# Cross attention 0 of a two-layer decoder: a looped schedule replaced by an unrolled one, with work moved between engines

**Profiler page.** The page is one execution under the profiler, slowest core; times in us unless marked ns, Lnnn a source line. Parts: engine busy times, 40 slices in busy tenths (PEclk is TensorE's granted clock), DMA queues, the critical chain, the costliest instruction groups (busy, mean ns, idle before and its releaser), DMA issues. The chain is left out here.

```text
span 3227.9 us, 40008 instructions
## 1 busy us (share of the span) xinstructions
PE 2812.8 (87%) x15460; PEld 1676.6 (52%) x15460; DVE 1735.4 (54%) x2867; ACT 1024.8 (32%) x1328; POOL 500.1 (15%) x606
## 2 busy tenths in 40 slices
PE   7999976775798899699989999599999699996999
PEld 3444434443222322266668887355555577774655
DVE  5777766775888888433111111477776354542232
ACT  2444432332455555312112222144444122121110
POOL 2232222222111210000400000210100111210000
PEclk9999998988899999899989999799999799998999
DMA  6252411001011111210145553543422100000000
GB/s 97 34 67 34 50 25 46 23 23 38 32 34 49 49 36 34 75 59 14 52 136 182 183 191 127 78 52 46 55 33 23 56 2 1 2 0 30 19 13 20
DMA packets 152287, 171.11 MB, mean 53 GB/s; under 512 B 25020, under 2 KB 138812, under 8 KB 152124
## 3 DMA queue, kind: packets, MB, share of 16 engines
q1 hardware_dynamic: 147160, 154.56, 21.0%
q0 software_dynamic: 4992, 14.69, 1.5%
HBM read 88.70 MB, written 25.17 MB: 35 GB/s over the span
## 5 line engine op out<-in xcount | busy, mean ns | idle before, releaser
L884 DVE TENSOR_REDUCE a1Mx<-ps 128x2 f32<-128x1024 f32 x256 | 306.2, 1215 | 32.2 <-PE ps L718 29.0
L803 ACT ACTIVATE a1Pt<-ps 128x1024 f32<-128x1024 f32 x256 | 257.3, 1022 | 200.8 <-PE ps L696 200.2
L884 DVE TENSOR_REDUCE a2Mx<-ps 128x4 f32<-128x512 f32 (+2 forms) x192 | 196.7, 1041 | 52.1 <-PE ps L678 51.9
L884 DVE TENSOR_REDUCE a0Mx<-ps 128x4 f32<-128x512 f32 (+2 forms) x192 | 196.7, 1041 | 47.4 <-PE ps L678 46.0
L803 ACT ACTIVATE a0Pt<-ps 128x1024 f32<-128x1024 f32 (+1 forms) x192 | 164.0, 880 | 161.6 <-PE ps L701 160.0
L803 ACT ACTIVATE a2Pt<-ps 128x1024 f32<-128x1024 f32 (+1 forms) x192 | 164.1, 880 | 160.8 <-PE ps L678 160.8
L2038 PE MATMUL ps<-e_w,e_hT 128*128 128x256 f32 x768 | 172.2, 382 | 12.3 <-ACT e_hT L2065 12.3
L2065 ACT ACTIVATE e_hT<-ps,e_b 128x256 f32<-128x256 f32 x192 | 80.6, 471 | 301.4 <-PE ps L2029 301.4
L2029 PE MATMUL ps<-e_xsT,e_w 128*128 128x256 f32 x768 | 172.2, 383 | 2.5 <-DMA e_w<-L_ffn_W 2.5
L678 PE MATMUL ps<-mask_q,identb 128*128 128x128 bf16 (+2 forms) x704 | 174.2, 248 | 0.0
L2038 PEld LDWEIGHTS ps<-e_w,e_hT 128*128 128x128 f32 x768 | 143.9, 190 | 36.7 <-ACT e_hT L2065 18.1
(11 more groups left out here) (283 smaller groups left out, 5211.5 us busy)
## 6 DMA issues: line engine op xcount, KB each, us to landing
e_w<-L_ffn_W SPq DMA_DIRECT2D x48, 1024.0 KB, 7.5
a0Q<-a0parts SPq DMA_DIRECT2D x64, 128.0 KB, 4.1
a0K<-a0parts SPq DMA_DIRECT2D x64, 128.0 KB, 5.6
a1Q<-a1parts SPq DMA_DIRECT2D x128, 64.0 KB, 2.6
a1K<-a1parts SPq DMA_DIRECT2D x128, 64.0 KB, 2.6
a2Q<-a2parts SPq DMA_DIRECT2D x64, 128.0 KB, 3.9
a2K<-a2parts SPq DMA_DIRECT2D x64, 128.0 KB, 5.7
sorted_rows<-x0zeros SPq DMA_DIRECT2D x8, 768.0 KB, 3.6
```

The source lines that it names most:

```text
L803: nc.scalar.activation(to[:, hs[0]:hs[-1] + 1, 0:w], unit_view(bank, len(hs), w), ACT.Exp, scale=1.0 / math.sqrt(HD)).then_inc(A["exp_done ...
L884: nc.vector.reduce_max(cols, unit_view(bank, len(hs), w), AX.X).then_inc(A["max_done"], 1)
```

**Starting point.**

| What | us |
|---|---|
| median of the timed runs | 3234.2 |
| the profiled execution's own time | 3229.53 |
| its span in the profile | 3227.9 |
| TensorE busy (PE) | 2812.8 (87%) |
| VectorE busy (DVE) | 1735.4 (54%) |
| ScalarE busy (ACT) | 1024.8 (32%) |
| GpSimd busy (POOL) | 500.1 (15%) |

**Task.**

```python
x = x + _L0_attn_ref(_layernorm(x), ...)
x = x + _L0_xattn_ref(_layernorm(x), ctx_1024, ctx_1024, Wq, bq, Wk, bk, Wv, bv, We, be)
...
def _L0_xattn_ref(Q, K, V, Wq, bq, Wk, bk, Wv, bv, We, be):
    q = (Q @ Wq + bq).reshape(B, L, H, E)
    k = (K @ Wk + bk).reshape(B, S, H, E)
    v = (V @ Wv + bv).reshape(B, S, H, E)
    scores = jnp.einsum('blhe,bshe->bhls', q, k)
    A = jax.nn.softmax(scale * scores, axis=-1)
    out = jnp.einsum('bhls,bshd->blhd', A, v).reshape(B, L, H * E)
    return out @ We + be
```

**Change tried.** The loop and its three stages are replaced by one list of steps for all 32 query tiles, which every engine goes through unrolled. Scores alternate between PSUM units 0 and 1; all other steps alternate between units 2 and 3. The transposes of a tile come three tiles after its scores, the value product and the output later still, and the steps of the next batch are spread over the four tiles. ScalarE normalises the rows (with the negated mean times rstd from GpSimd as its bias), GpSimd adds the output bias to x. The values' mask is gone: VectorE writes only the two blocks that aren't zero, into buffers zeroed once. Two context buffers take the place of one, the probabilities have one buffer instead of two, the output weights are waited for apart, and the new semaphores are cleared at the end.

```diff
+                shared = {"at": 0}
+                def side(kind, *arg):
+                    step(kind, *arg, unit_no=2 + shared["at"] % 2)
+                    shared["at"] += 1
+                def plan():
...
+                    for n in range(4 * B + 10):
+                        b, t = n // 4, n % 4
+                        if b < B:
+                            step("scores", b, t, unit_no=n % 2)
+                        if b < B and t == 1 and b + 2 < B:
+                            step("stats", b + 2)
+                        if t == 3 and 0 <= b - 1 < B:
+                            side("mix", b - 1)
+                        if 0 <= n - 3 < 4 * B:
+                            side("turn", (n - 3) // 4, (n - 3) % 4)
+                        if b + 1 < B:
+                            if t == 0:
+                                side("rows", b + 1)
+                            elif t == 1:
+                                side("queries", b + 1)
+                            elif t == 2:
+                                side("context", b + 1)
+                                side("keys", b + 1)
+                                if b + 2 < B:
+                                    step("ctx_load", b + 2)
+                                    step("apply", b + 2)
+                            else:
+                                side("values", b + 1)
+                        if t == 0 and 0 <= b - 2 < B:
+                            side("out", b - 2)
...
 # GpSimd
+                            if kind == "stats":
+                                pool.wait_ge(C["stats_ready"], n)
+                                link(nc.gpsimd.tensor_scalar_add(var_eps[:], mv[:, :, 1], EPS))
+                                link(nc.gpsimd.tensor_tensor(out=rstd[:], in0=var_eps[:], in1=half_neg[:], op=ALU.pow))
+                                link(nc.gpsimd.tensor_tensor(out=neg_mean[:], in0=mv[:, :, 0], in1=rstd[:], op=ALU.mult))
+                                nc.gpsimd.tensor_scalar(neg_mean[:], neg_mean[:], -1.0, 1.0, ALU.mult, ALU.mult)\
+                                    .then_inc(C["rstd_ready"], 1)
+                            elif kind == "apply":
...
+                                pool.wait_ge(C["xn_ready"], n * QT)
+                                rows = x_row(b).rearrange("p (t d) -> p t d", d=D)
+                                nc.gpsimd.tensor_tensor(out=rows, in0=rows,
+                                                        in1=bo[:].rearrange("p (o d) -> p o d", o=1).broadcast_to([P, QT, D]),
+                                                        op=ALU.add).then_inc(C["bias_done"], 1)
+                            elif kind == "scores":
+                                pool.wait_ge(C["rs_ready"], n)
+                                nc.gpsimd.tensor_tensor(out=Pq[:, t, :, :], in0=Pq[:, t, :, :],
+                                    in1=rs[:, t, :].rearrange("p (h o) -> p h o", o=1).broadcast_to([P, H, SC]),
+                                    op=ALU.mult).then_inc(C["p_done"], 1)
...
 # TensorE
+                        def take(u, sem, n):
+                            if u in reader:
+                                pe.wait_ge(*reader[u])
+                            reader[u] = (sem, n)
...
+                            elif kind == "keys":
...
+                                pe.wait_ge(C["ctxT_done"], n)
+                                take(u, C["k_done"], n)
...
+                            elif kind == "scores":
...
+                                take(u, C["shift_done"], n)
...
 # ScalarE
+                        def exp_of(n):
+                            t = (n - 1) % 4
+                            act.wait_ge(C["shift_done"], n)
+                            rows = Pq[:, t, :, :].rearrange("p h s -> p (h s)")
+                            nc.scalar.activation(rows, rows, ACT.Exp, scale=1.0 / math.sqrt(HD)).then_inc(C["xexp_done"], 1)
+                        waiting = []
+                        for kind, arg, n, u in steps:
+                            if kind == "scores":
+                                waiting.append(n)
+                                if n <= 3:
+                                    exp_of(waiting.pop())
+                            elif kind == "apply":
+                                act.wait_ge(C["rstd_ready"], n)
...
+                                for t in range(QT):
+                                    nc.scalar.activation(xn[:, t, :], x_tile(b, t), ACT.Identity, bias=neg_mean[:, t:t + 1],
+                                                         scale=rstd[:, t:t + 1]).then_inc(C["xn_ready"], 1)
+                            elif kind == "context":
+                                act.wait_ge(C["ctxT_ready"], n)
+                                nc.scalar.activation(ctxT[:].rearrange("p k n -> p (k n)"), unit(u)[:, 0:DC * P], ACT.Copy).then_inc(C["ctxT_done"], 1)
...
+                            elif kind == "turn":
+                                act.wait_ge(C["pT_ready"], n)
+                                nc.scalar.activation(PT[:, :, t * P:(t + 1) * P], unit(u).rearrange("p (c n) -> p c n", n=P),
+                                                     ACT.Copy).then_inc(C["pT_done"], 1)
+                                if waiting:
+                                    exp_of(waiting.pop())
...
 # VectorE
+                            elif kind == "scores":
+                                dve.wait_ge(C["s_ready"], n)
+                                link(nc.vector.reduce_max(top[:, t, :], sc, AX.X))
+                                nc.vector.tensor_tensor(Pq[:, t, :, :], sc, top[:, t, :].rearrange("p (h o) -> p h o", o=1).broadcast_to([P, H, SC]),
+                                    ALU.subtract).then_inc(C["shift_done"], 1)
+                                if n > 1:
+                                    sums(n - 1)
```

More of the change, by code:

```diff
@@ L138, in bass_decoder @@
         A = {n: ctx.enter_context(nc.semaphore("a_" + n)) for n in ATTENTION_SEMS}
+        C = {n: ctx.enter_context(nc.semaphore("c_" + n)) for n in CROSS_SEMS}
         ps = ctx.enter_context(nc.psum_tensor("ps", [P, 8, 512], F32))
@@ L959, in cross_attention @@
                 wo = sb(st, tag + "wo", [P, NC, D])
                 kmask = sb(st, tag + "kmask", [P, J * SC])
-                vmask = sb(st, tag + "vmask", [P, PW])
                 bq = sb(st, tag + "bq", [P, NC])
                 bk = sb(st, tag + "bk", [P, NC])
-                bv = sb(st, tag + "bv", [P, width])
+                bv = sb(st, tag + "bv", [P, D])
                 bo = sb(st, tag + "bo", [P, D])
-                ctx2 = sb(st, tag + "ctx2", [P, D])
+                ctx2 = [sb(st, f"{tag}ctx{i}", [P, D]) for i in range(2)]
@@ L967, in cross_attention @@
                 zeros = sb(st, tag + "zeros", [P, 1, D])
+                neg_mean = sb(st, tag + "neg_mean", [P, QT])
                 ctxT = sb(st, tag + "ctxT", [P, DC, P])
                 Kd = [sb(st, f"{tag}Kd{i}", [P, NC, J * SC]) for i in range(2)]
-                Vd = [sb(st, f"{tag}Vd{i}", [P, H // 2, PW]) for i in range(2)]
+                Vd = [sb(st, f"{tag}Vd{i}", [P, HC, 2 * HD]) for i in range(2)]
                 qT = [sb(st, f"{tag}qT{i}", [P, NC, S]) for i in range(2)]
-                Pq = [sb(st, f"{tag}Pq{i}", [P, QT, H, SC]) for i in range(2)]
@@ L973, in cross_attention @@
-                top = [sb(st, f"{tag}top{i}", [P, QT, H]) for i in range(2)]
-                rs = [sb(st, f"{tag}rs{i}", [P, QT, H]) for i in range(2)]
-                PT = sb(st, tag + "PT", [P, H // 2, S])
+                Pq = sb(st, tag + "Pq", [P, QT, H, SC])
+                top = sb(st, tag + "top", [P, QT, H])
+                rs = sb(st, tag + "rs", [P, QT, H])
+                PT = sb(st, tag + "PT", [P, HC, S])
                 OT = sb(st, tag + "OT", [P, NC, S])
-                NQ = NC // 2
@@ L980, in schedule @@
[L980 to L1004, removed]
+                steps = []
@@ new lines, in cross_attention, with step @@
+                count = {}
+                def step(kind, *arg, unit_no=None):
+                    count[kind] = count.get(kind, 0) + 1
+                    steps.append((kind, arg, count[kind], unit_no))
+                shared = {"at": 0}
[3 more added lines that the diff above has]
+                def plan():
+                    step("ctx_load", 0)
+                    step("ctx_load", 1)
+                    step("stats", 0)
+                    step("apply", 0)
+                    side("context", 0)
+                    side("rows", 0)
+                    step("stats", 1)
+                    side("keys", 0)
+                    side("queries", 0)
+                    step("apply", 1)
+                    side("values", 0)
+                    for n in range(4 * B + 10):
[23 more added lines that the diff above has]
+                            side("out", b - 2)
@@ L1006, in cross_attention @@
+                plan()
                 with nc.Block() as block:
```

(196 more changed lines are left out.)

263 lines of the change are left out of this document (91 added, 172 removed).

**Predicted.** Bound by an order, not an engine, then by TensorE: 25.6 + 3.5 = 29.1 us a batch against 34.1, 40 us over 8, plus 4 us at the start, less about 1 us for semaphores: 3191 us, range 3168 to 3214.

**Effect.** New time over old: 0.9825, so faster.

The changed kernel takes 3179.3 us (median of 4 runs, 3177.88 to 3186.11) against 3236.7 us before: a ratio of 0.9825, with a 95% interval from 0.9804 to 0.9845. 57.4 us are gone.

The account below looks back on a forecast made before the run.

Parts of the forecast that it names:

- VectorE's late read is what TensorE waits for: Cross attention 0: TensorE stands still 4.1 us a batch at one scores step until VectorE has read the PSUM unit.
- Two alternating scores units take that wait away: Cross attention 0, scores: two units that alternate let TensorE run two tiles ahead; 35.4 us of idle time stood there.
- VectorE is relieved of some 4.3 us a batch: Cross attention 0: normalisation (3.1 us) and bias sum (1.23 us) leave VectorE, which falls to about 19.6 us a batch.
- TensorE's work is the bound, at 25.6 us a batch: Cross attention 0: TensorE's work stays, 22.51 of 30 us busy, so it becomes the bound at 25.6 us a batch.
- Waits of 3.5 us a batch stay: Cross attention 0: some 3 us for the keys' matmuls and 0.5 us for rstd remain on top of 25.6 us.
- The keys' wait for the context copied behind the exponential: Keys' matmuls wait some 3 us a batch, as ScalarE copies the turned context only behind the same tile's exponential.
- The one for rstd: ScalarE's normalisation waits for rstd, which GpSimd makes behind a 1.9 us product; taken as 0.5 us a batch.
- 5 us a batch, 40 us in all: Cross attention 0: a batch takes 29.1 us, 5 us less than 34.1, times 8 gives 40 us.
- Start 4 us shorter, about 1 us for the semaphores: Start: context and rows no longer wait for all weights, worth 4 us; clearing the new semaphores costs about 1 us.

**Why the prediction was right, and which of its steps were not.**

The forecast was 3191 us, in a range from 3168 to 3214, and faster; measured were 3179.3 us. The gain was forecast at 43 us and measured at 57; the forecast fell short by 11.6 us in the batches and by 3 us at the start. The main cause of the gain is the place of two steps in VectorE's queue. In the kernel before, the normalisation of the next batch's rows (2.87 us) and the bias sum (1.23 us) stood ahead of the read of the third tile's scores. The fourth tile's scores needed that PSUM unit, so TensorE stood idle 4.1 us a batch, and the next 5.04 us ran at a granted clock of 0.50. With nothing but these steps and the statistics they need moved to the head of VectorE's turn (one pass of the loop), on the same engine, with the same three units and the same loop, the old kernel took 3193.7 us instead of 3235.4, its batch 28.17 us instead of 34.09, and its stage 252.0 us instead of 295.3. That is 43.3 of the 57.3 us by which the change shortened the stage.

- *VectorE's late read is what TensorE waits for.* Right, and it carried the forecast: the idle time ahead of the scores fell from 36.7 to 0.5 us. The prediction took the normalisation and the bias sum only as load on VectorE; that they made this read late by standing ahead of it, it did not name.
- *Two alternating scores units take that wait away.* This step failed. With a fourth unit in rotation the old kernel took 3224.1 us instead of 3235.4, because the row transposes then waited 3.82 us for the same late reads. With a single scores unit the changed kernel took 3189.4 us, 10.1 above its 3179.3, and the waits for that unit were 6.6 us in the whole stage: a tile's shift (VectorE's subtraction of the maximum, its last read of the unit) is done about 2.5 us behind its scores, and the list has other matmuls there.
- *VectorE is relieved of some 4.3 us a batch.* Right as a load (24.66 to 20.15 us busy), but not needed in the new order: with both steps back on VectorE the changed kernel took 3184.4 us, 5.1 more, in runs that overlap its own.
- *TensorE's work is the bound, at 25.6 us a batch.* The mechanism held, the size was off, and this is the largest missed term: TensorE was busy 22.88 us a batch, on the same matmuls. The 25.6 us were read at a clock of 0.89 in a stretch of 30 us (a whole batch before has 26.08); without the 4.1 us wait the clock of the steady batches was 1.00. When the wait was filled in the old kernel with matmuls that nobody reads, the scores behind it took 1.98 instead of 3.78 us. That alone gave little (6.5 us over the kernel), since VectorE's reads stayed late and in some batches the queries fell to the half clock instead.
- *Waits of 3.5 us a batch stay.* 4.46 us of idle time did, so this miss of 1.0 us hides a part of the 2.7 us missed in the busy time. The keys' wait for the context copied behind the exponential was 2.84 us, as forecast at 3. The one for rstd was put at 0.5 us and was 1.28: ScalarE waits 4.06 us for GpSimd's negated mean and copies the value product's result only behind the four normalisations, and the values' matmuls wait for that copy.
- *5 us a batch, 40 us in all.* 6.75 us a batch, and 51.6 us between the first and the last shift (248.3 to 196.7 us).
- *Start 4 us shorter, about 1 us for the semaphores.* The start, from the first statistics to the first shift, went from 27.9 to 20.9 us. With the first context loaded behind the weights again it was 22.9, so the early context is worth 2.0 us of it. The rest fits the new order (queries ahead of values, rows ahead of the weights), which was not tried alone. The end, from the last shift on, grew by 1.3 us; what the clearing of the semaphores has of it was not measured alone.

What stays open: a part of the 14 us between the moved steps alone (252.0 us) and the whole change (238.0). 5.6 us of it lie in the start; 10.6 us lie between the first and the last shift, where the granted clock, the 2.0 us a batch that TensorE stands idle at the start of a turn of the loop and the spread of the steps weren't told apart; the end takes 2.2 us back.

**What to carry to other kernels.**

An engine's queue is an order of releases: look, for each read that frees a buffer, at what stands ahead of it in that queue, and move work for a later step out of its way, to where the engine has slack (here the head of the turn, where VectorE stood idle for 7.24 us in the batch shown), before buying more buffers or moving it to another engine. A busy time taken at a granted clock below 1.00 is no floor; look at what the engine did just before the clock fell, since taking that wait away can shorten the work behind it too. Compare idle time and busy time apart: one wait here cost the clock in one kernel and not in another. A gain of several parts is cheap to take apart by making the smallest one in the old kernel first.

**What the runs showed of the hardware that was not expected.**

**The clock behind the same wait.** In the changed kernel and in two of its variants TensorE is idle 2.85 us ahead of the keys. The busy times of the wait and of what follows, in the changed kernel, then in the run with the steps back on VectorE:

```profile
590.82:593.67 2.85, 0.01 (x2) 0.01 (x1) 2.78 (x4) 2.17 (x3) 0.00 (x0) 1.00 0.33 104
593.67:596.50 2.83, 2.83 (x16) 1.59 (x16) 1.41 (x2) 0.00 (x0) 2.59 (x3) 1.00 0.66 220
```

```profile
623.58:626.43 2.85, 0.01 (x1) 0.00 (x0) 2.78 (x4) 2.18 (x3) 0.00 (x0) 1.00 0.37 106
626.43:630.92 4.49, 4.49 (x13) 2.41 (x13) 2.57 (x6) 0.00 (x0) 3.13 (x3) 0.62 0.43 142
```

Behind an equal wait the clock was 1.00 in one kernel, 0.62 in the other, and 0.50 with one scores unit. The variant with the late context, whose batches were not edited, lost 4.8 us between its first and last shift, with a clock of 0.83 to 1.00 there. So a part of the 5 to 10 us of these variants came through the clock and not through longer waits; whether their edits brought that about, and what decides it, is open. The Trainium skill, "TensorE: Matmul & The Clock Gate", section "Part 1: The HAM clock gate", has it that the throttled clock is the default and activity releases it. The 0.50 behind the 4.11 us of idle time in the kernel before agrees with that, and so does the full clock behind the filled wait.

**A normalisation that takes twice as long beside GpSimd.** Four of VectorE's 128x256 normalisations took 2.87 us in the kernel before, while GpSimd's 1.92 us product ran, and 1.38 us at the head of the turn, with GpSimd at rest. The view of that tile in the kernel before (min/median/max ns) has the one that was held:

```profile
L192 DVE TENSOR_SCALAR xn<-X,mv,rstd x4: 320/402/1993, 643.5 to 646.0; 128x256 f32 x4
```

One of the four took 1993 ns, about as long as the product, so 1.5 of the 4.1 us ahead of the late read were this. The Trainium skill, "SBUF — State Buffer", section "Who interferes with whom", tells of a port pair that VectorE and GpSimd share under an exclusive lock, with `tensor_scalar` among the operations that can take it. The trace agrees, with one instruction held and not all four slowed.
